# Unread products in TensorE's waits at the beginning, an early table on ScalarE, and a normalisation moved to VectorE

## What was changed

TensorE, at the beginning, gets 18 `hold_` calls, each of which waits on a semaphore and then writes two products of a zero tile that nobody reads. The three older `keep_clock` calls (5, 4 and 6 products) are moved forward. ScalarE runs an exponential on one column ahead of everything else. The third group of the first attention is normalised by VectorE's `a_normalize(2)` in place of ScalarE's `a_center(2)` and `a_scale(2)`. On all four engines the order of the calls ahead of the loop is changed; the loop and the end stay as they were.

```diff
+        first_table = sb("first_table", [P, 1])
...
+            def hold_o(b, _):
+                pe.wait_ge(s_ao9, b)
+                keep_clock(2, bank_o)
+
+            def hold_q(b, _):
+                pe.wait_ge(s_aT[0], b)
+                keep_clock(2, bank_q)
...
+            keep_clock(5, bank_o)
             a_transpose(0)
+            keep_clock(4, bank_o)
             a_scores(0)
             a_transpose(1)
-            keep_clock(5, bank_o)
             a_transpose(2)
+            keep_clock(6, bank_o)
+            a_scores(1)
             a_transpose(3)
-            a_scores(1)
             a_probs(0, 0)
+            a_probs(0, 1)
+            a_values(0)
+            a_scores(2)
+            hold_q(1, 2)
+            a_probs(1, 0)
+            hold_k(1, 1)
+            hold_o(1, 1)
+            hold_o(1, 3)
             a_transpose(4)
...
             act.wait_ge(s_setup, 3)
+            nc.scalar.activation(first_table[:, :], minus_half[:, 0:1], ACT.Exp)
...
-            a_values(0)
             a_transposed(0)
             a_transposed(1)
             a_transposed(2)
+            a_exps(0)
+            a_values(0)
...
-            a_center(2)
             squares_of(2, 0, 0)
...
-            a_scale(2)
-            copy_pT(0, 1, 1)
-            copy_oT(0, 0)
...
+            copy_paT(0)
+            a_normalize(2)
+            add_attention(0, 0)
             sum_squares(2, 0)
```

More of the change, by code:

```diff
@@ L595, in _ @@
             rest_of_wqkv(0, 0)
+            a_spread(4)
+            a_power(0)
+            a_spread(5)
+            rest_of_wqkv(0, 1)
             rotary_tables(1)
[L597 to L600, removed]
             rest_of_wqkv(0, 2)
@@ L606, in _ @@
             inverse_norms(0, 0)
+            normalize(0, 0, 0)
             add_rotated(0, 0, 1)
             add_rotated(0, 1, 0)
-            normalize(0, 0, 0)
             normalize(0, 0, 1)
@@ L612, in _ @@
             inverse_norms(0, 1)
-            add_rotated(1, 0, 0)
-            add_rotated(1, 0, 1)
             normalize(0, 1, 0)
             normalize(0, 1, 1)
+            add_rotated(1, 0, 0)
+            inverse_norms(1, 0)
+            add_rotated(1, 0, 1)
             add_rotated(1, 1, 0)
-            inverse_norms(1, 0)
             normalize(1, 0, 0)
             normalize(1, 0, 1)
+            rest_of_w1(0)
+            rest_of_wqkv(1, 0)
+            rest_of_wqkv(1, 1)
+            add_rotated(1, 1, 1)
             inverse_norms(1, 1)
-            add_rotated(1, 1, 1)
+            a_power(2)
+            add_rotated(2, 0, 0)
             normalize(1, 1, 0)
-            rest_of_w1(0)
-            a_power(2)
-            rest_of_wqkv(1, 0)
             normalize(1, 1, 1)
-            add_rotated(2, 0, 0)
+            rest_of_wqkv(1, 2)
             add_rotated(2, 0, 1)
             inverse_norms(2, 0)
+            rest_of_w1(1)
             normalize(2, 0, 0)
-            rest_of_wqkv(1, 1)
-            rest_of_wqkv(1, 2)
-            rest_of_w1(1)
             normalize(2, 0, 1)
+            reciprocal_deviation(0)
+            add_rotated(2, 1, 0)
             add_bias(0)
-            add_rotated(2, 1, 0)
-            reciprocal_deviation(0)
             inverse_norms(2, 1)
@@ L735, in keep_clock, with hold_k, hold_v, hold_t @@
                     nc.tensor.matmul(bank[:, 256:384], idle[:, :], idle[:, :], start=True, stop=True)
+            def hold_o(b, _):
[4 more added lines that the diff above has]
+                keep_clock(2, bank_q)
+            def hold_k(b, _):
+                pe.wait_ge(s_aT[1], b)
+                keep_clock(2, bank_k)
+            def hold_v(_):
+                pe.wait_ge(s_axT, BATCH)
+                keep_clock(2, bank_v)
+            def hold_t(_):
+                pe.wait_ge(s_adif, BATCH)
+                keep_clock(2, bank_t0)
             def shift_of_biases():
@@ L1017, in late @@
                 transpose_h(u + 1)
+            keep_clock(5, bank_o)
             a_transpose(0)
+            keep_clock(4, bank_o)
             a_scores(0)
             a_transpose(1)
-            keep_clock(5, bank_o)
             a_transpose(2)
+            keep_clock(6, bank_o)
+            a_scores(1)
             a_transpose(3)
-            a_scores(1)
             a_probs(0, 0)
-            a_transpose(4)
[L1028 to L1031, removed]
-            a_values(0)
-            a_transpose(5)
-            a_probs(1, 0)
-            a_probs(1, 1)
+            a_probs(0, 1)
[6 more added lines that the diff above has]
+            hold_o(1, 3)
+            a_transpose(4)
+            hold_k(1, 2)
+            a_probs(1, 1)
+            hold_q(2, 1)
+            a_transpose(5)
+            a_scores(3)
+            a_values(1)
+            hold_q(2, 2)
+            a_probs(2, 0)
+            hold_o(2, 2)
             a_transpose(6)
-            a_scores(3)
-            a_probs(2, 0)
-            a_values(1)
             a_probs(2, 1)
+            a_transpose(7)
             a_scores(4)
-            a_transpose(7)
+            hold_o(2, 1)
+            hold_q(3, 2)
             a_values(2)
+            hold_v(2)
+            hold_o(3, 1)
+            a_scores(5)
+            hold_v(1)
+            transpose_h(0)
             a_probs(3, 0)
+            hold_q(3, 1)
             a_probs(3, 1)
-            a_scores(5)
-            transpose_h(0)
+            project(0, 0, 0)
             a_values(3)
-            project(0, 0, 0)
+            project(0, 0, 2)
+            hold_o(4, 3)
             a_probs(4, 0)
+            hold_k(3, 2)
             project(0, 0, 1)
             a_probs(4, 1)
-            project(0, 0, 2)
             project(0, 1, 0)
@@ L1057, in _ @@
             a_scores(6)
+            project(0, 1, 1)
             a_probs(5, 0)
-            project(0, 1, 1)
             a_probs(5, 1)
@@ L1063, in _ @@
             a_scores(7)
+            project(1, 0, 0)
             a_probs(6, 0)
-            project(1, 0, 0)
+            project(1, 0, 1)
             a_probs(6, 1)
             transpose_q(0, 0)
-            project(1, 0, 1)
+            a_values(6)
             transpose_k(0, 0)
-            a_values(6)
             project(1, 0, 2)
+            hold_o(7, 1)
+            hold_o(7, 3)
+            project(1, 1, 0)
+            scores(0, 0)
             a_probs(7, 0)
-            scores(0, 0)
-            project(1, 1, 0)
+            project(1, 1, 2)
             a_probs(7, 1)
@@ L1077, in _ @@
             a_values(7)
+            transpose_h(2)
             transpose_q(0, 1)
@@ L1080, in _ @@
             transpose_k(0, 1)
-            project(1, 1, 2)
-            transpose_p(0, 0, 1)
             scores(0, 1)
             transpose_p(0, 0, 0)
-            transpose_h(2)
+            transpose_p(0, 0, 1)
             transpose_k(1, 0)
             project(2, 0, 0)
-            project(2, 0, 2)
+            project(2, 0, 1)
             transpose_q(1, 0)
-            project(2, 0, 1)
+            attend(0, 0)
             scores(1, 0)
+            transpose_o(0, 0)
             transpose_p(0, 1, 1)
-            attend(0, 0)
-            transpose_o(0, 0)
             transpose_p(0, 1, 0)
             project(2, 1, 0)
+            project_o(0, 0)
             transpose_q(1, 1)
+            transpose_k(1, 1)
+            project(2, 0, 2)
+            attend(0, 1)
+            scores(1, 1)
             project(2, 1, 1)
[L1099 to L1102, removed]
             transpose_o(0, 1)
             transpose_p(1, 0, 0)
-            scores(1, 1)
             project_o(0, 1)
             transpose_p(1, 0, 1)
+            project(2, 1, 2)
+            attend(1, 0)
             transpose_h(3)
-            attend(1, 0)
             pe.wait_ge(s_w1_lo, DEPTH)
@@ L1184, in a_exps @@
                 if exists(b - 1):
+                    act.wait_ge(s_aT_ps[0], b)
                     act.wait_ge(s_aT_ps[1], b)
@@ L1409, in _ @@
             a_transposed(2)
+            a_exps(0)
+            a_values(0)
+            a_copy(0, 0)
+            a_copy(0, 1)
             a_transposed(3)
-            a_exps(0)
-            a_copy(0, 0)
-            a_transposed(4)
[L1414 to L1419, removed]
+            a_exps(1)
+            a_output(0)
+            a_values(1)
+            round_wqkv(0, 0)
+            a_copy(1, 0)
@@ L1420, in _ @@
+            masks()
+            a_transposed(4)
             a_copy(1, 1)
             a_exps(2)
-            a_values(1)
-            a_values(2)
[L1424 to L1431, removed]
+            a_output(1)
+            a_transposed(5)
+            a_transposed(6)
+            a_copy(2, 0)
+            round_wqkv(0, 1)
@@ L1432, in _ @@
+            a_copy(2, 1)
+            a_exps(3)
+            a_transposed(7)
+            a_output(2)
+            a_values(2)
+            round_hT(0)
             a_copy(3, 0)
+            round_wqkv(0, 2)
             a_copy(3, 1)
-            round_hT(0)
-            round_wqkv(0, 2)
+            a_output(3)
```

(101 more changed lines are left out.)

## The program it belongs to

```python
x = L0_attn_x                                 # 8 batches x 256 tokens x 128
x = layernorm(x + first_attention(x))         # 16 heads of 8; even tokens only, segments of 128
x = layernorm(x + transformer(x, ...))        # 2 layers, each on all 8 batches

def first_attention(x):                       # q = k = v = the even tokens
    o = softmax(q @ k.T / sqrt(8)) @ v        # per segment of 64 even tokens and head
    den = o.sum(-1); return o * (den / den)   # put back at the even tokens

def layer(x):                                 # 8 heads of 64, windows of 64 tokens
    q, k, v = split(shift(x) @ wqkv)
    q, k = rotary(l2norm(q) * qs, l2norm(k) * ks)
    x = x + local_attention(q, k, v) @ wo
    a, g = split((layernorm(shift(x)) * lg + lb) @ w1 + b1)
    return x + (a * gelu(g)) @ w2 + b2
```

## Where the time went without the edit

| what | before |
|---|---|
| time, median of 3 (lowest to highest) | 414.69 us (412.87 to 415.12) |
| the profiled execution: its time, its span | 416.83 us, 414.9 us |
| PE, busy share of the span | 377.7 us, 91% |
| DVE | 336.7 us, 81% |
| ACT | 312.3 us, 75% |
| POOL | 307.7 us, 74% |
| mean granted clock of TensorE | 0.945 |

### Its profile

The page is one execution under the profiler, slowest core; times in us unless marked ns, Lnnn a source line. Parts: engine busy times, 40 slices in busy tenths (PEclk is TensorE's granted clock), DMA queues, the critical chain, the costliest instruction groups (busy, mean ns, idle before and its releaser), DMA issues.

```text
span 414.9 us, 13261 instructions
## 1 busy us (share of the span) xinstructions
PE 377.7 (91%) x4446; PEld 315.5 (76%) x4446; DVE 336.7 (81%) x752; ACT 312.3 (75%) x952; POOL 307.7 (74%) x274
## 2 busy tenths in 40 slices
PE   3869899878999999999999999999999999999863
PEld 2647588666978787878787878788888888878753
DVE  1676887775898989898989898999999999986543
ACT  2575766898787878787878787888888888869610
POOL 4744677697887878787878787888888889886231
PEclk9966686899999999999999999999999999999976
DMA  5621110033111111111111113110212121212000
GB/s 165 225 87 9 60 45 2 2 89 97 52 47 51 44 51 44 51 44 51 44 51 44 51 44 111 57 55 32 76 33 74 36 72 39 59 34 66 21 13 19
DMA packets 25529, 23.29 MB, mean 56 GB/s; under 512 B 9588, under 2 KB 18462, under 8 KB 25502
## 3 DMA queue, kind: packets, MB, share of 16 engines
q1 hardware_dynamic: 25502, 22.93, 18.2%
HBM read 4.92 MB, written 1.05 MB: 14 GB/s over the span
## 4 chain that ended last, share of the span: by engine, by line
PE 60%; DVE 11%; issue 9%; ACT 8%; DMA 5%; POOL 3%; SPq 2%; DVEq 0%; POOLq 0%; ACTq 0%
PE banks L779 11%; PE banks L938 7%; PE banks L868 6%; PE banks L911 5%; PE banks L885 4%; PE banks L951 3%; DMA x_parts<-x_parts 3%; PE banks L844 3%; PE banks L799 3%; PE banks L814 2%; PE banks L847 2%; PE banks L724 2%; PE banks L832 2%; PE banks L711 2%; PE banks L900 2%
## 5 line engine op out<-in xcount | busy, mean ns | idle before, releaser
L506 POOL TENSOR_TENSOR rnorm<-ssf,minus_half 128x16 f32<-128x16 f32 x32 | 93.9, 2936 | 24.4 <-DVE ssf L1660 24.3
L1287 ACT ACTIVATE probs<-banks,smin 128x128 f32<-128x128 f32 x256 | 90.8, 394 | 2.1 <-DVE smin L1667 2.1
L1287 ACT ACTIVATION_READ_ACCUMULATOR probs<-banks,smin 128x1 f32 x256 | 60.3, 236 | 0.0
L498 POOL TENSOR_TENSOR qrot<-rot_c,rot_s 128x512 f32<-128x512 f32 x32 | 40.9, 1279 | 19.3 <-DVE rot_s L1641 18.2
L779 PE MATMUL banks<-wqkv_hi,hT_hi 128*128 128x512 f32 (+1 forms) x96 | 44.5, 464 | 1.4 <-DVE hT_lo L1721 1.3
L1318 ACT ACTIVATE wqkv_sb<-banks,b_sb 114x256 f32<-114x256 f32 (+1 forms) x48 | 22.6, 474 | 29.3 <-PE banks L938 28.9
L1638 DVE TENSOR_TENSOR rot_c<-banks,rot_tab 128x512 f32<-128x512 f32 x64 | 43.6, 682 | 0.8 <-PE banks L779 0.6
L1655 DVE TENSOR_REDUCE ss<-squares 128x16 f32<-128x1024 f32 x32 | 38.7, 1210 | 6.1 <-issue 5.2
L1641 DVE TENSOR_TENSOR rot_s<-banks,rot_tab 128x512 f32<-128x512 f32 x64 | 43.5, 679 | 0.0
L868 PE MATMUL banks<-ident,probs 128*128 128x128 f32 x256 | 39.3, 281 | 2.5 <-DVE qT L1672 2.5
L1667 DVE TENSOR_REDUCE smin<-banks 128x8 f32<-128x1024 f32 x32 | 38.5, 1203 | 3.4 <-PE banks L847 3.4
(11 more groups left out here) (136 smaller groups left out, 1123.8 us busy)
## 6 DMA issues: line engine op xcount, KB each, us to landing
V<-V_next SPq DMA_DIRECT2D x32, 256.0 KB, 2.3
Vmix<-V_next SPq DMA_DIRECT2D x16, 128.0 KB, 2.3
Vmix<-V SPq DMA_DIRECT2D x16, 128.0 KB, 2.4
wqkv_sb<-in_L_ffn_wqkv_dram SPq DMA_DIRECT2D x2, 768.0 KB, 9.3
xs<-X SPq DMA_DIRECT2D x12, 128.0 KB, 2.0
out_dram<-wqkv_sb SPq DMA_DIRECT2D x8, 128.0 KB, 1.8
x_parts<-x_parts SPq DMA_DIRECT2D x16, 56.0 KB, 2.1
X<-in_L_ffn_w_dram SPq DMA_DIRECT2D x2, 341.0 KB, 7.3
```

Source lines behind the costliest of these rows:

```text
L498: nc.gpsimd.tensor_tensor((qrot, krot)[which][t][:, :], rot_c[t][:, which, :], rot_s[t][:, which, :], ALU.add).then_inc((s_qrot, s_krot)[w ...
L506: nc.gpsimd.tensor_tensor(rnorm[t][:, :], ssf[t][:, :], minus_half[:, :], ALU.pow).then_inc(s_rnorm[t], 1)
L1287: last = nc.scalar.activation(probs[t][:, h, :], bank_s[:, half, P * (h % 4):P * (h % 4) + P], ACT.Exp, bias=smin[t][:, h:h + 1], scale=-1 ...
```

## Timing with the edit

Run time went up by 0.72%.

The changed kernel took 417.25 us (415.0 to 418.61, 7 runs) against 414.69 us (412.87 to 415.12, 7 runs): a ratio of 1.0072, with a 95% interval from 1.0041 to 1.0103. It is slower by 0.7%, where 2.3% faster was forecast. The two profiled executions lie at opposite ends of their kernels' runs (416.83 us before, above all seven timed runs of before; 415.0 us after, the fastest of seven), so the spans of the two traces, 414.9 and 413.2 us, stand the other way round from the medians; the traces are read for stages, and not for the total.

The account below looks back on a forecast made before the run. The prediction took TensorE's slow clock ahead of the loop as the bound, with VectorE's 47.4 us next. Terms 5 + 1.5 + 3 = 9.5 us took 414.7 to about 405 us, range 396.5 to 413.

Parts of the forecast that it names:

- TensorE's clock: From 20 to 80 us, ahead of the loop: a full clock in place of 0.72 gains 5 us, holds paid for.
- the early table: At the very beginning: ScalarE's table load early and the values of batch 0 later gain 1.5 us.
- VectorE's normalisation: Last stretch ahead of the loop: VectorE replaces ScalarE's two passes over batches 3 to 7, counted as 3 us.
- what the beginning gains reaches the end almost whole: Behind the beginning all engines start from the same state, only earlier or later, so the 9.5 us should reach the end.
- The further fall in the stretch of the biases' one-column products: Ahead of the loop: the clock may fall once more there, one reason to take 5 us of 14.8 us.
- The row of 1.28 us: At the very beginning: the chain's time in ScalarE's first table load and values copy, taken as 1.28 us.
- The price inside: Last stretch ahead of the loop: ten tiles take VectorE about 2.0 us, from three such tiles in 0.61 us.
- The rival named in the prediction: Ahead of the loop: clock still falls, 36 unread products take about 16 us ahead of useful work, about 419 us; slower 0.08.

## Afterwards

### Why the prediction was wrong

The forecast was 405 us, from gains of 5 us by TensorE's clock, 1.5 us by the early table and 3 us by VectorE's normalisation, with the statement that what the beginning gains reaches the end almost whole. On the chip where most kernels ran, the kernel before took 413.74 us and the changed one 417.67 us, 3.9 us more and not 9.5 us less. Two steps failed. The gain did not reach the end whole, which makes 5.1 us of these 13.4 us, and it was 1.2 us in size, 8.3 us less than was counted.

**The kernel became slower because the added instructions displaced the packets in which TensorE's program is fetched.** The step that failed is that the gain of the beginning reaches the end almost whole, since all engines start the loop from the same state. They don't: unread products cost more than TensorE's time: they are instructions, and the prediction put that at nothing. The change puts 144 of them into TensorE's program, ahead of a loop that it does not touch, and from there on every packet in which the program is fetched begins at another instruction. In the loop and the tail four such packets then stood in the way of the small transfers that shift rows by one token: these took 2.9 to 3.5 us and not 2.1, at the same four places in two traces of the changed kernel, and VectorE's statistics and all behind them waited. With 112 more TensorE instructions that do nothing but wait, which bring the packets back to where they were, the kernel took 412.58 us, against 417.67 us for the changed kernel on the same chip. Its ratio to the kernel before went from 1.0089 to 0.9979. In the traces of this pair the loop begins at 103.33 us in both, and the end comes 3.2 us earlier in the one with the added waits; the rest of the 5.1 us isn't placed by a trace, but the profiled execution with the added waits, 414.19 us, was the slowest of its ten. The other direction agrees: with 144 such waits put into the kernel before and nothing else changed, the same four transfers took 2.8 to 3.4 us, and loop and end took 312.2 us in place of 308.8. In all traces, loop and end took 308.0 to 310.4 us in the five kernels in which no packet of TensorE's queue slows these transfers, and 312.2 to 312.5 us in the three traces in which four do. That 144 moved four packets onto the chain, and that none stood there before, is an accident of the count; only 0, 144 and 256 were tried.

The size of the packets agrees with the Trainium skill, "Runtime: NRT & Kernel Launch", section "Instruction fetch mechanics": each engine's instructions come in blocks of 16 KiB, 256 instructions, over a DMA queue that the engine's sequencer drives itself. Here 17 packets moved 0.28 MB, and 256 added instructions put the packets back. The page also calls the crossing of a block mostly hidden; what it costs TensorE itself no run here shows, but the transfer that the packet meets came 0.7 to 1.4 us late. The Trainium skill states in "DMA: Bandwidth & Descriptors", section "Queues, rings and completion order", that a DMA engine turns to another queue only when it has drained a packet. The traces agree in size: behind the change of loops the packet keeps one engine for 0.9 us (1.4% of 16 engines in 4.0 us), and the transfer, which is complete when its last part is, comes 1.0 us late. That the packet and the late part stand on the same one of the 16 engines is inferred from this, as the traces don't tell the engines apart.

**The gain of the beginning was also far smaller than 9.5 us.** With the packets out of the way the whole change is worth 413.74 - 412.58 = 1.2 us (ratio 0.9979, interval 0.9949 to 1.0008), which is not clear of zero. The early table alone, in the kernel before, had the same ratio.

- *The clock, 5 us.* This was counted from a granted clock of 0.72 between 20 and 80 us. That was one execution. It took 416.83 us, more than any of the seven timed runs beside it, and that difference stood in the table and was passed over. The same kernel with nothing but an early table showed 0.91 in that stretch and began its loop at 101.22 us, where the changed kernel's two traces have 100.66 and 103.33 us. So most runs had little to win. The mechanism itself is real: without the 18 holds, and with no packet of TensorE's queue in the way, the changed kernel took 416.75 us, 4.2 us more than with holds and packets in place, at a clock of 0.77 and not 0.89. But a part of that only restores what the new orders lose, since the nearly unchanged kernel held 0.91 without the holds. The further fall in the stretch of the biases' one-column products, which the prediction allowed for, came: the granted clock from 60 to 75 us was 0.89 and 0.66 in the changed kernel's two traces. The Trainium skill, "TensorE: Matmul & The Clock Gate", section "What's actually happening", warns that the number of matmuls at the slow clock differs between runs of one kernel; the runs agree that the clock differs: 25 runs of before have means from 0.948 to 0.977.
- *The early table, 1.5 us.* Alone it brought about 0.9 us, with an interval that reaches zero. The first exponential came 1.1 us earlier. The row of 1.28 us is the table load alone; the values copy took another 1.07 us.
- *VectorE's normalisation, 3 us.* This was right in kind, and in the traces in size. Giving it back to ScalarE began the loop 2.9 us later, and cost 1.2%, some 5 us, by ratios from two chips that leave some 2 to 8 us, although VectorE had hardly a gap there: the transfers to `X` wait for the last tile, and VectorE reaches it sooner. The price inside was too low: ten tiles took VectorE 4.8 us in the changed kernel and 3.7 us with the packets put back, not 2.0, as the chain's row of three tiles in 0.61 us is a part of four that take 1.1 us in VectorE's timeline; ScalarE's two passes took 6.9 us in the kernel before and 9.7 us when put back.

The parts measured one by one, 4.2, 3 to 5 and 0.9 us, add up to 8 to 10 us, and the whole without disturbed transfers gives 1.2 us. The parts therefore don't add, or the new orders lose some 7 to 9 us that the parts win back. Which of the two it is stays open; the new orders were not run without the other parts.

The rival named in the prediction, unread products that stand in TensorE's way at half clock and make it about 419 us, isn't what happened: the clock from 20 to 80 us was 0.97 and 0.89 in the two traces of the changed kernel, and the holds are worth 4.2 us, not a cost. That rival had the side, and nearly the time, by luck; its mechanism was wrong.

### What to carry to other kernels

An instruction added to TensorE's program moves all its later instruction packets (the other engines' programs weren't tried), and a kernel whose critical path runs through 2 us transfers can lose 1 us at each one that a packet meets; so look at the instruction queue beside every transfer on the chain, and try a padding up to a multiple of 256 instructions before an edit is judged by its time. Take the clock of a stage from several executions, and compare the profiled execution's own time with the timed runs first: where it lies above all of them, what it shows to be won may not be there in the others.

### What the runs showed of the hardware

An instruction packet of TensorE that met a small transfer took 0.9 to 1.4 us of one DMA engine (1.4% of 16 engines in 4.0 us; 1.7% in 5.0 us), and the 7.5 KB transfer landed after 2.8 to 3.5 us and not 2.0 to 2.1. One packet is enough for that.

Waits that are already met are not free on an idle TensorE. With 52 wait instructions ahead of it the first transpose began at 7.16 us and not 3.64, and with 62 more the first scores began 6.4 us after the transpose's end; in the trace such waits follow each other every 0.11 us. In the changed kernel 112 of them, 16 to 28 at a place where TensorE waited for something else, left the start of the loop where it was, at 103.33 us.
